# Flamingo block with a mixture of experts on one core: the first tile's down projection moved ahead of a step's first up group

## The chip, the cores and the metric

The kernel runs on one core of a Trainium2 chip. The metric is the device time of one execution in microseconds (us), the median of several runs. The page of the profile and all views of the trace come from one further execution, the profiled one, whose time is given beside them. TensorE is written PE there, its weight loads PEld, VectorE DVE, ScalarE ACT, GpSimd POOL, the DMA queue of SyncE SPq.

## The reference, cut to what matters

```python
# x: (4, 512, 512), 2048 tokens of 512 features
x = x + tanh(g_xattn[0]) * xattn(layernorm(x), ctx_512, W_k, b_k, ln_gamma, ln_beta)
x = x + tanh(g_ffn[0]) * ffn(layernorm(x), gate_weight, w_gate, w_up, w_down, sw_gate, sw_up, sw_down)

def ffn(x, ...):                       # T = 2048, H = 512
    scores = softmax(x @ gate_weight.T)            # 8 experts
    cw = the two largest scores of each token, normalised, else 0
    g = silu(x @ w_gate[e].T) * (x @ w_up[e].T)    # 8 routed experts of width 352
    y = sum over e of cw[:, e] * (g @ w_down[e].T)
    return y + (silu(x @ sw_gate.T) * (x @ sw_up.T)) @ sw_down.T    # shared MLP, width 704
```

The change touches the last line alone, the shared MLP: gate, up and down.

## The kernel before, in words

The 2048 tokens are 16 tiles of 128, taken as 8 pairs of two tiles. For each pair the kernel computes attention logits, x1 (the sum after attention), the normalised tokens, the routing to experts, and the shared MLP. The routed tokens are scattered to DRAM, and a last stage of 39 slot tiles (`slot_steps`) runs the routed experts over them. Wide values are held as two 16-bit halves, high and low, and each product is three matmuls (`PRODUCTS`): high by high, high by low, low by high. Meanwhile the experts' weights are loaded in 64 eighths, scaled and split into halves by ScalarE (`split_eighth`, line 661) and VectorE (`weight_low`, line 843).

Each engine has an order written out by hand: one queue of instructions, with waits on semaphores. `step(m)` exists once for every engine, for m = 0 to 6; pair 7 follows with an order of its own. In step m the shared MLP of pair m runs, beside the down projection of pair m - 1, the routing of both, and the attention of pairs m + 1 and m + 2.

The width of 704 is done in thirds of 256, 256 and 192 columns, counted U = 3m + k. For a third:
- TensorE makes the gates (`third_gate`, 24 matmuls of 256 columns, line 1335, into g_ps and xt_ps in turn) and then up (`third_up`, also 24 of line 1335, into u_ps; 12 for the last third). `third_up` waits on `hidden_ready`, as u_ps must have been read for the third before.
- ScalarE makes the tanh of the gates (`third_tanh`, line 673).
- VectorE multiplies gate and tanh (`third_gate`, lines 851 to 859), then multiplies by up (`third_hidden`, line 868 for the first two thirds, 871 for the last; it waits on `up_ready` and counts `hidden_ready`).
- ScalarE rounds the result to its high half (`third_high`, lines 683 to 687); GpSimd subtracts for the low half (`third_low_half`, lines 455 and 460, counting `hidden_low`); for the 64 columns left over in the last third VectorE does it (`half_low_half`, line 878, counting `half_low`).

`pair_down(m, t)` projects tile t of pair m back to 512 features: 4 chunks of 3 matmuls (line 1376), then a wait on `hidden_low` of the last third and on `half_low`, then 3 matmuls of the fifth chunk and 2 of the remainder (line 1394).

VectorE's `step(m)` begins, for m > 0, with the lines that set the order around the change:

```python
attention_add(n)
...
    third_gate(m, 0)
    half_low_half(m - 1)
    route_ranks(m - 1)
weight_low(i)
...
    attention_var(n)
    third_hidden(m, 0)
attention_norm(n)
```

So on VectorE the product that waits for `third_up(m, 0)` stands behind `half_low_half(m - 1)`, and `attention_norm` (line 969, which waits for GpSimd's root, line 477) and the rest of the step stand behind it. The step ends with `weight_low` of its last eighth. Further down in the same step VectorE chooses the experts (`route_choose`, lines 981 to 1000), whose counts TensorE's `router_ranks(m)` (lines 1324 and 1325) waits for, the last thing in TensorE's step. In step 0 VectorE also splits the shared weights (`shared_low`, lines 829 to 836), which the down of pair 0 waits for.

Of the kernel before, what the change touches and what calls it, by code (L numbers as in the profile page):

```python
# [49 lines left out]
def flamingo_block(nc, x, xT, ctxT, wkT, bk, gates, gamma, beta, gwT, ssrc, wsrc, out):  # L50
# [16 lines left out]
    with ctx:  # L67
# [1175 lines left out]
        def _(pe):  # L1243
# [8 lines left out]
            def prep_keys(b):  # L1252

                pe.wait_ge(kv_centred, b + 1)
                for c in range(HC):
                    mm = pe.transpose(prep_ps[b][:, c * P:(c + 1) * P], kv_t[:, b, c * P:(c + 1) * P], id32)
                mm.then_inc(kv_transposed, 1)

            def prep_xkv(b):

                pe.wait_ge(kv_keys_out, b + 1)
                pe.wait_ge(xt_loaded[b], 16)

                cols = slice(2 * P, I) if b == 0 else slice(0, I)
                for c in range(HC):
                    mm = pe.matmul(prep_ps[b][:, cols], kv_keys[b % 2][:, c, :], x_t[b][:, c, cols],
                                   start=(c == 0), stop=(c == HC - 1))
                mm.then_inc(xkv_ready, 1)
# [10 lines left out]
            def sims(n):  # L1279
                if n:  # L1280
                    pe.wait_ge(xkv_out, n // 2 + 1)
                else:
                    pe.wait_ge(columns_out, 1)
                for t in range(2):
                    if n:

                        pe.wait_ge(sims_left, 2 * n - 1 + t)
                    at = (2 * (n % 2) + t) * P
                    pe.matmul(sim_ps[:, t, :], xkv_t[:, n // 2, at:at + P], kv_t[:, n // 2, :], start=True, stop=True)\
                      .then_inc(sims_ready, 1)  # L1290

            def turn_tokens(n, t):

                pe.wait_ge(tokens_low, 2 * n + t + 1)
                ps = turn_ps[t] if n else first_turn_ps[t]
                if n > 1:
                    pe.wait_ge(rows_ready, 2 * n - 3 + t)
                elif n == 1:
                    pe.wait_ge(xkv_out, B)
                for h in range(2):  # L1300
                    for c in range(HC):
                        mm = pe.transpose(ps[:, h, c, :], halves(n, t)[:, c, h, :], id16[:, :])
                mm.then_inc(tokens_in_psum, 1)

            def router_logits(m):
                pe.wait_ge(tokens_turned, 2 * m + 2)
                if m == 0:
                    pe.wait_ge(router_split, 1)
                    pe.wait_ge(xkv_out, 1)
                else:  # L1310

                    pe.wait_ge(ranks_left, m)
                for t in range(2):
                    for c in range(HC):
                        for i, (a, b) in enumerate(PRODUCTS):
                            mm = pe.matmul(logits_ps[:, t * E:(t + 1) * E], ring[:, m % 2, t, a, c, :],
                                           router_hl[:, b, c, :],
                                           start=(c == 0 and i == 0), stop=(c == HC - 1 and i == 2))
                mm.then_inc(logits_ready, 1)

            def router_ranks(m):

                pe.wait_ge(counts_ready, m + 1)
                pe.matmul(ranks_ps, below[:, :], both[:, :, :].rearrange("p t e -> p (t e)"), start=True, stop=False)
                mm = pe.matmul(ranks_ps, ones[:, :], before[:, 2 * m:2 * m + 2, :].rearrange("p t e -> p (t e)"),
                               start=False, stop=True)
                if m == NPAIR - 1:
                    mm = pe.matmul(totals_ps, ones[:, :], before[:, 2 * NPAIR, :], start=True, stop=True)
                mm.then_inc(ranks_ready, 1)

            def pair_block(m, ps, at, stride):

                for c in range(HC):
                    for i, (a, b) in enumerate(PRODUCTS):
                        mm = pe.matmul(ps, ws[:, b, at + c * stride:at + c * stride + P], ring[:, m % 2, :, a, c, :],  # L1335
                                       start=(c == 0 and i == 0), stop=(c == HC - 1 and i == 2))
                return mm

            def third_gate(m, k):

                U = THIRDS * m + k
                if k == 0:
                    pe.wait_ge(tokens_turned, 2 * m + 2)
                if m == 0:

                    pe.wait_ge(shared_low_made, 2 * k + 2)
                    pe.wait_ge(xkv_out, 2)
                if U > 1:
                    pe.wait_ge(gate_left, U - 1)
                at, stride = (k * BLOCK, PAIR) if k < 2 else (LAST_GATE, P)  # L1350
                pair_block(m, gate_ps[U % 2][:, 0:PAIR], at, stride)
                at = at + P if k < 2 else LAST_MIX
                pair_block(m, gate_ps[U % 2][:, PAIR:2 * PAIR], at, stride).then_inc(gate_ready, 1)

            def third_up(m, k):

                U = THIRDS * m + k
                if m == 0:

                    pe.wait_ge(shared_low_made, 2 * k + 2)  # L1360
                    pe.wait_ge(xkv_out, 3)
                pe.wait_ge(hidden_ready, U)
                if k < 2:
                    at = k * BLOCK + HC * PAIR
                    pair_block(m, u_ps[:, 0:PAIR], at, PAIR)
                    pair_block(m, u_ps[:, PAIR:2 * PAIR], at + P, PAIR).then_inc(up_ready, 1)
                else:
                    pair_block(m, u_ps[:, 0:PAIR], LAST_UP, P).then_inc(up_ready, 1)

            def pair_down(m, t):  # L1370

                cols = slice(t * P, (t + 1) * P)

                def chunk(j, first):
                    for i, (a, b) in enumerate(PRODUCTS):
                        mm = pe.matmul(d_ps[:, t, :], hid_t[:, a * FULL + j, cols],  # L1376
                                       ws[:, b, SDOWN + j * H:SDOWN + (j + 1) * H], start=(first and i == 0), stop=False)

                pe.wait_ge(hidden_low, THIRDS * m + 2)
                if m == 0:  # L1380
                    pe.wait_ge(shared_low_made, SHARED_CHUNKS + 1)
                    pe.wait_ge(pad_cleared, 1)
                    pe.wait_ge(xkv_out, B)
                if m < NPAIR - 1:
                    pe.wait_ge(tokens_turned, 2 * m + 3 + t)
                else:
                    pe.wait_ge(rows_ready, 2 * m - 1 + t)
                for j in range(FULL - 1):
                    chunk(j, j == 0)
                pe.wait_ge(hidden_low, THIRDS * m + 3)  # L1390
                pe.wait_ge(half_low, m + 1)
                chunk(FULL - 1, False)
                for b in range(2):
                    mm = pe.matmul(d_ps[:, t, :], hid_t[:, 2 * FULL, cols],
                                   ws[:, b, SDOWN + FULL * H:SDOWN + (FULL + 1) * H], start=False, stop=(b == 1))
                mm.then_inc(down_ready, 1)

            def step(m):
                third_gate(m, 0)
                third_up(m, 0)  # L1400
                if m:
                    pair_down(m - 1, 0)
                    pair_down(m - 1, 1)
                else:
                    prep_keys(3)
                    sims(2)
                router_logits(m)
                if m == 0:
                    prep_xkv(3)
                third_gate(m, 1)  # L1410
                third_up(m, 1)
                turn_tokens(m + 1, 0)
                third_gate(m, 2)
                turn_tokens(m + 1, 1)
                if m + 3 < NPAIR:
                    sims(m + 3)
                third_up(m, 2)
                router_ranks(m)
# [29 lines left out]
            for m in range(NPAIR - 1):  # L1448
                step(m)
# [29 lines left out]
            m = NPAIR - 1  # L1479
# [98 lines left out]
```

## Time and profile before

| | us |
|---|---|
| median of 3 runs | 501.59 |
| lowest and highest | 500.37, 501.96 |
| the profiled execution | 500.54 |
| its span, first to last instruction | 498.6 |
| TensorE matmuls busy | 462.7 |
| VectorE busy | 348.9 |
| ScalarE busy | 182.3 |
| GpSimd busy | 184.1 |

The span is what the trace shows; the profiled execution's own time is 1.9 us more. Times in the rows are us from the span's start. Up to about 60 us the inputs are prepared and step 0 runs; steps 1 to 6 reach to about 221 us, pair 7 to about 252 us, and the slot stage fills the rest. A matmul's end is modelled in the trace, so a group of 24 shows some 0.16 us more than the distance to the start of the next.

### The profile page before, as it was taken

The numbers are of one execution on the slowest core, as the hardware profiler recorded it, in microseconds if no ns is written. First come the engines' busy times: TensorE is split into PE (matmuls) and PEld (weight loads), VectorE is DVE, ScalarE is ACT, GpSimd is POOL, SyncE is SP. The second block draws the span as 40 slices with busy tenths as digits, with TensorE's granted clock in tenths as the row PEclk, the third lists the DMA queues.
The fourth block names the chain that finished last, engine by engine and source line by source line (L and its number), as shares of the span: only waits on it lengthen the run. The fifth ranks groups of instructions, "written<-read, shape, count | busy, mean of one in ns | idle before, by whom it ended". The sixth has DMA issues, their size and how long they took to land.

```text
span 498.6 us, 11953 instructions
## 1 busy us (share of the span) xinstructions
PE 462.7 (93%) x3364; PEld 303.4 (61%) x3365; DVE 348.9 (70%) x786; ACT 182.3 (37%) x370; POOL 184.1 (37%) x184
## 2 busy tenths in 40 slices
PE   6989789898989898999979999999999999999991
PEld 5556548575766666696636566556666666566650
DVE  2579799898989899898965556665565666555540
ACT  2686646475665564654421111111111111111110
POOL 2011317161533425265302334433433444344342
PEclk9999999999999999999989999999999999999996
DMA  7992247585858665578754544455564455555533
GB/s 242 414 407 89 88 151 239 167 274 178 268 167 277 206 212 175 176 226 280 223 144 68 86 85 86 85 90 97 88 107 87 85 86 88 92 98 98 95 44 43
DMA packets 59134, 77.43 MB, mean 155 GB/s; under 512 B 12000, under 2 KB 32096, under 8 KB 58592
## 3 DMA queue, kind: packets, MB, share of 16 engines
q1 hardware_dynamic: 50928, 58.17, 38.1%
q0 software_dynamic: 8176, 18.88, 20.1%
q8 instruction: 17, 0.28, 0.2%
q14 instruction: 13, 0.11, 0.1%
HBM read 47.06 MB, written 29.96 MB: 154 GB/s over the span
## 4 chain that ended last, share of the span: by engine, by line
PE 56%; DVE 27%; issue 5%; ACT 4%; POOL 4%; DMA 2%; POOLq 0%; DVEq 0%; ACTq 0%
PE d_ps L1471 15%; PE g_ps L1454 14%; PE u_ps L1454 14%; DVE wr L843 5%; PE d_ps L1376 3%; PE sim_ps L1462 3%; POOL slots_d L491 2%; DVE wr L952 2%; DVE mask L993 2%; PE g_ps L1335 2%; PE u_ps L1335 2%; DVE stats_x L959 2%; DVE wr L938 2%; DVE wr L931 2%; DVE stats_x L907 1%
## 5 line engine op out<-in xcount | busy, mean ns | idle before, releaser
L546 POOL DMA_INDIRECT out<-rows,meta x39 | 60.7, 1558 | 70.1 <-DMA out<-rows,meta 37.4
L1454 PE MATMUL u_ps<-wr,slots_t 128*128 x468 | 83.5, 316 | 0.0
L1471 PE MATMUL d_ps<-wr,stage 128*128 x351 | 82.1, 380 | 0.3 <-DVE stage L894 0.3
L1454 PE MATMUL g_ps<-wr,slots_t 128*128 x468 | 76.9, 315 | 3.0 <-issue 2.0
L1235 DVE TENSOR_SCALAR rows<-d_ps,meta,ffn_gate 128x512 f32<-128x512 f32 x39 | 31.6, 810 | 53.9 <-PE d_ps L1471 37.0
L1454 PEld LDWEIGHTS g_ps<-wr,slots_t 128*128 128x128 f16 x468 | 45.5, 98 | 33.5 <-issue 8.6
L1335 PE MATMUL u_ps<-ring,ws 128*128 128x256 f16 x480 | 56.4, 273 | 7.5 <-DVE act_h L871 7.4
L466 POOL TENSOR_TENSOR stage<-act_h,stage 128x352 f16<-128x352 f32 x39 | 32.9, 843 | 81.8 <-ACT stage L697 81.8
L697 ACT ACTIVATE stage<-act_h 128x352 f16<-128x352 f32 x39 | 19.4, 496 | 114.5 <-DVE act_h L888 114.5
L1454 PEld LDWEIGHTS u_ps<-wr,slots_t 128*128 128x128 f16 x468 | 44.7, 99 | 21.0
L1335 PEld LDWEIGHTS u_ps<-ring,ws 128*128 128x128 f16 x480 | 46.3, 98 | 17.1 <-DVE act_h L871 8.8
L1471 PEld LDWEIGHTS d_ps<-wr,stage 128*128 128x128 f16 x351 | 34.3, 98 | 36.5 <-issue 0.4
L1376 PE MATMUL d_ps<-ws,hid_t 128*128 128x512 f16 x240 | 54.7, 379 | 0.3 <-POOL hid_t L460 0.3
L843 DVE SCALAR_TENSOR_TENSOR wr<-stage,wr 128x544 f16<-128x544 f32 x64 | 47.3, 755 | 9.9 <-ACT wr L661 9.7
L894 DVE COPY stage<-sim_ps 128x768 f16<-128x768 f16 x39 | 21.7, 558 | 39.8 <-PE sim_ps L1462 35.5
L1173 DVE STREAM_TRANSPOSE slots_t<-ring 128x1024 f16<-128x1024 f16 x39 | 48.2, 1235 | 1.1 <-DMA ring<-slots_d 1.1
L695 ACT ACTIVATE act_h<-g_ps 128x352 f32<-128x352 f32 x39 | 18.1, 463 | 78.9 <-PE g_ps L1454 78.9
L661 ACT ACTIVATE wr<-stage 128x544 f16<-128x544 f32 x64 | 39.3, 647 | 12.9 <-DMA stage<-wsrc 12.9
L491 POOL DMA_INDIRECT slots_d<-wr,slot_of x32 | 34.0, 1061 | 20.6 <-DVE wr L1026 14.2
L1376 PEld LDWEIGHTS d_ps<-ws,hid_t 128*128 128x128 f16 x240 | 23.2, 98 | 27.1 <-POOL hid_t L460 0.8
L1335 PE MATMUL g_ps<-ring,ws 128*128 128x256 f16 x288 | 35.1, 281 | 0.2 <-ACT ring L624 0.2
L1335 PE MATMUL xt_ps<-ring,ws 128*128 128x256 f16 x288 | 33.4, 273 | 0.0
(196 smaller groups left out, 611.8 us busy)
## 6 DMA issues: line engine op xcount, KB each, us to landing
stage<-wsrc SPq DMA_DIRECT2D x64, 272.0 KB, 3.4
ring<-slots_d SPq DMA_DIRECT2D x156, 64.0 KB, 2.9
wr<-ssrc SPq DMA_DIRECT2D x4, 1088.0 KB, 18.1
wr<-xT SPq DMA_DIRECT2D x4, 1024.0 KB, 12.7
wr<-x SPq DMA_DIRECT2D x8, 512.0 KB, 5.7
x_d<-wr SPq DMA_DIRECT2D x16, 256.0 KB, 4.5
rows<-x_d SPq DMA_DIRECT2D x16, 256.0 KB, 4.3
out<-rows SPq DMA_DIRECT2D x16, 256.0 KB, 3.3
```

What stands on the lines that cost most here:

```text
L466: pool.tensor_tensor(act_hl[:, p, 1, 0:F], act_h[:, p, 0:F], act_hl[:, p, 0, 0:F], ALU.subtract)\
L491: pool.indirect_dma_start(out=slots_d, out_offset=bass.IndirectOffsetOnAxis(slot_of[:, m, c, t:t + 1], 0), in_=slot_rows(m, fp32)[:, t, :] ...
L546: pool.indirect_dma_start(out=out, out_offset=bass.IndirectOffsetOnAxis(meta[:, 1 - r, 0:1].bitcast(i32), 0), in_=rows[:, 1 - r, :], in_of ...
L661: act.activation(wr[:, e, 0, u * CHUNK:(u + 1) * CHUNK], stage[:, i % STAGES, :], ACT.Copy, scale=WSCALE)\
L843: dve.scalar_tensor_tensor(w[:, 1, :], stage[:, i % STAGES, :], WSCALE, w[:, 0, :], ALU.mult, ALU.subtract).then_inc(eighth_low, 1)
L894: dve.tensor_copy(act_t[:, p, :, :, :], ht_v).then_inc(hidden_left, 1)
L1173: dve.transpose(slots_t[:, r, :, :, :].rearrange("p s c (b j) -> p b (s c) j", b=Q), grouped[:, r, :].rearrange("p (b k j) -> p b k j", b= ...
L1235: dve.tensor_scalar(rows[:, 1 - r, :], d_ps[:, 1 - r, :], w, ffn_gate[:, 0:1], ALU.mult, ALU.mult)\
L1335: mm = pe.matmul(ps, ws[:, b, at + c * stride:at + c * stride + P], ring[:, m % 2, :, a, c, :], start=(c == 0 and i == 0), stop=(c == HC - ...
L1376: mm = pe.matmul(d_ps[:, t, :], hid_t[:, a * FULL + j, cols], ws[:, b, SDOWN + j * H:SDOWN + (j + 1) * H], start=(first and i == 0), stop= ...
L1454: mm = pe.matmul(ps[:, 0:F], xs[:, a, c, :], w[:, b, at + c * F:at + (c + 1) * F], start=(c == 0 and i == 0), stop=(c == HC - 1 and i == 2))
L1471: mm = pe.matmul(d_ps[:, p, :], act_t[:, p, a, c, :], w[:, b, DOWN + c * H:DOWN + (c + 1) * H], start=(c == 0 and i == 0), stop=(c == FC - ...
```

## The change

In TensorE's `step(m)` for m > 0, the down projection of tile 0 of the preceding pair is issued between the first gates and the first up group; before, it came behind the up group. The down of tile 1 stays where it was. The other engines' orders, pair 7's order and all instructions are the same.

```diff
             def step(m):
                 third_gate(m, 0)
+                if m:
+                    pair_down(m - 1, 0)
                 third_up(m, 0)
                 if m:
-                    pair_down(m - 1, 0)
                     pair_down(m - 1, 1)
                 else:
                     prep_keys(3)
```

## Rows read from the trace of the kernel before

**Rows 1.** The page: busy time of each engine; the chain's shares by engine

```profile
PE 462.7 (93%) x3364; PEld 303.4 (61%) x3365; DVE 348.9 (70%) x786; ACT 182.3 (37%) x370; POOL 184.1 (37%) x184
...
PE 56%; DVE 27%; issue 5%; ACT 4%; POOL 4%; DMA 2%; POOLq 0%; DVEq 0%; ACTq 0%
```

**Rows 2.** Chain of waits, 45 to 240 us: start, length, engine and line

```profile
123.23 0.42 DVE hid_t L878
...
196.66 4.34 PE g_ps L1335 x24
...
234.93 2.63 PE g_ps L1335 x24
```

**Rows 3.** Timeline of TensorE in step 3: start, length, line, count, idle before

```profile
114.64 2.78 PE L1335 MATMUL xt_ps<-ring,ws 128*128 128x256 f16 x24
118.79 2.80 PE L1335 MATMUL u_ps<-ring,ws 128*128 128x256 f16 x24 [1.36 <-DVE act_h L871]
121.42 3.40 PE L1376 MATMUL d_ps<-ws,hid_t 128*128 128x512 f16 x15
...
125.09 3.40 PE L1376 MATMUL d_ps<-ws,hid_t 128*128 128x512 f16 x15
...
139.88 1.47 PE L1335 MATMUL u_ps<-ring,ws 128*128 128x256 f16 x12
```

**Rows 4.** Timeline of VectorE in step 3

```profile
118.31 0.42 DVE L871 SCALAR_TENSOR_TENSOR act_h<-act_h,u_ps 128x256 f32<-128x256 f32 x1
...
122.52 0.68 DVE L851 SCALAR_TENSOR_TENSOR act_h<-act_h,xt_ps 128x512 f32<-128x512 f32 x1
123.23 0.42 DVE L878 TENSOR_TENSOR hid_t<-act_h,hid_t 64x256 f16<-64x256 f32 x1
...
126.08 0.69 DVE L868 SCALAR_TENSOR_TENSOR act_h<-act_h,u_ps 128x512 f32<-128x512 f32 x1
127.00 0.16 DVE L969 SCALAR_TENSOR_TENSOR x_shift<-moments_x,x_r 128x2 f32<-128x2 f32 x1 [0.23 <-POOL x_r L477]
...
141.63 0.17 DVE L1000 TENSOR_TENSOR before<-before,both 128x8 f16<-128x8 f16 x1
```

**Rows 5.** Waits of TensorE, 64 to 200 us: total, times, longest

```profile
PE u_ps L1335 <- DVE act_h L871: 7.4, 5, 1.9
```

**Rows 6.** Timeline of GpSimd in step 3

```profile
112.58 1.17 POOL L455 TENSOR_TENSOR hid_t<-act_h,hid_t 128x512 f16<-128x512 f32 x1
119.56 0.67 POOL L460 TENSOR_TENSOR hid_t<-act_h,hid_t 128x256 f16<-128x256 f32 x1 [5.82 <-ACT hid_t L687]
```

**Rows 7.** Timeline of VectorE in step 1 (three rows) and step 6

```profile
65.39 0.67 DVE L836 SCALAR_TENSOR_TENSOR ws<-wr,ws 64x512 f16<-64x512 f32 x1
...
69.60 0.42 DVE L878 TENSOR_TENSOR hid_t<-act_h,hid_t 64x256 f16<-64x256 f32 x1
...
72.45 0.69 DVE L868 SCALAR_TENSOR_TENSOR act_h<-act_h,u_ps 128x512 f32<-128x512 f32 x1
...
208.00 0.69 DVE L868 SCALAR_TENSOR_TENSOR act_h<-act_h,u_ps 128x512 f32<-128x512 f32 x1
```

**Rows 8.** Timeline of TensorE: step 1, around step 6, first slot tile

```profile
64.86 2.79 PE L1335 MATMUL u_ps<-ring,ws 128*128 128x256 f16 x24 [1.94 <-DVE act_h L871]
...
196.45 0.18 PE L1324 MATMUL misc<-both,slots_t 128*128 128x16 f16 x1 [1.99 <-DVE before L1000]
...
196.56 4.45 PE L1335 MATMUL g_ps<-ring,ws 128*128 128x256 f16 x24
...
210.80 0.75 PE L1316 MATMUL misc<-router_hl,ring 128*128 128x8 f16 x24
...
253.97 2.60 PE L1454 MATMUL g_ps<-wr,slots_t 128*128 x12 [2.03 <-issue]
```

**Rows 9.** Windows: busy time of PE, PEld, DVE, ACT, POOL; granted clock; DMA

```profile
198.00:199.00 1.00, 1.00 (x7) 0.69 (x6) 0.96 (x5) 0.51 (x1) 0.00 (x0) 0.50 0.82 185
...
256.00:257.00 1.00, 1.00 (x5) 0.50 (x4) 0.49 (x1) 0.34 (x1) 0.00 (x0) 0.50 0.17 30
```

## Prediction

> **What bounds the kernel now.** I read the page first. Its busy times make TensorE look like the bound, and its chain gives TensorE 56% and VectorE 27% [rows 1]. Both are averages over stages, and the change touches one stage only: steps 1 to 6 of the shared MLP, about 60 to 221 us. So the second view is the chain of waits in order of time. Over steps 1 to 5 it runs from one VectorE operation to the next, with pieces of ScalarE and GpSimd; the half-width subtraction of line 878, at 123.23 us in step 3, is itself a piece of it, and between 62 and 196 us no piece is a matmul. From 196.66 us, the first gates of step 6, it stays on TensorE to about 237 us [rows 2]. The reader is to see that a microsecond added to VectorE in steps 1 to 5 arrives at the end, and so does one added to TensorE from step 6 on; a microsecond saved on TensorE before step 6 is worth nothing.
>
> Third come the timelines of TensorE and VectorE side by side in step 3, which steps 2 to 5 repeat [rows 3, 4]. TensorE does the first gates from 114.64 us, then waits 1.36 us for the previous pair's last hidden product (line 871), does up from 118.79 and down from 121.42. That wait is the idle time which the change means to fill. TensorE waited there 5 times, 7.4 us in all [rows 5].
>
> **What the change moves.** No instruction is added or removed; 17 matmuls of `pair_down(m - 1, 0)` are moved ahead of the 24 of `third_up(m, 0)`, six times. No DMA and no queue but TensorE's is touched. The waits inside the moved block come forward with it. Those at its head are met early: `hidden_low` of the first two thirds ends at 113.75 us on GpSimd [rows 6], before the gates are done. The waits ahead of its last chunk are not: `hidden_low` of the last third (GpSimd, 119.56 + 0.67 = 120.23 us [rows 6]) and `half_low` (VectorE line 878, 123.23 + 0.42 = 123.65 us [rows 4]). Today the down begins at 121.42, needs 12 matmuls before it asks for them, and finds both done: it costs nothing, by a margin of 0.4 us (121.42 + 2.59 = 124.01 against 123.65). That cover is what the change takes away.
>
> **Step 3 worked out.** Down takes 125.09 - 121.42 = 3.67 us for 17 matmuls, 0.216 us each: 2.59 for the 12 of the first four chunks, 1.08 for the last five [rows 3]. Gates and up take 121.42 - 118.79 = 2.63 each.
> - The gates end at 114.64 + 2.63 = 117.27; the 12 matmuls run at once and end at 119.86. So the wait of 1.36 is filled.
> - TensorE then waits for `half_low`: 123.65, plus 0.06 for the hand-over (line 871 ends at 118.73 and TensorE starts at 118.79 [rows 3, 4]) is 123.71. The new wait is 3.85 us. Behind it on TensorE stand the up group and all the rest of the step.
> - Five matmuls and the up group: 123.71 + 1.08 + 2.63 = 127.42. VectorE sees `up_ready` 0.19 later (a last matmul ends 0.16 after the next could start, 2.79 against 2.63, and some 0.03 of hand-over): 127.61.
> - VectorE wants to start `third_hidden(m, 0)` (line 868) at 126.08 [rows 4]. It now waits 1.53 us, and this is its own, critical queue. Put as a loop: from the end of line 878 to line 868 VectorE has 126.08 - 123.65 = 2.43 us of other work, while TensorE needs 0.06 + 1.08 + 2.63 + 0.19 = 3.96. The order of VectorE is fixed, so nothing from behind line 868 can fill the hole.
> - Given back: VectorE's wait of 0.23 for GpSimd before line 969 [rows 4] falls into the new hole.
>
> So each step is longer by 1.53 - 0.23 = 1.30 us. Does TensorE become the bound elsewhere? From the start of down to the end of the last up group it takes 139.88 - 121.42 = 18.46, less the 3.67 moved away, plus 1.31 for that half-size group: 16.10 us; VectorE takes 141.80 - 126.08 - 0.23 = 15.49 from line 868 to the routing counts (line 1000) that TensorE's ranks wait for [rows 3, 4]. TensorE comes 0.36 to the ranks after them, which only shortens its next wait from 3.85 to about 3.5. ScalarE's tanh and its copies of the transposes follow TensorE's groups, which move against line 868 by a few tenths of a microsecond, less than those results lie ready today. The weight loads hang on VectorE's line 843 and move with it.
>
> Step 1 ends the same way by another road: before pair 0's down may start, `shared_low_made` must have counted the last split of the shared weights (line 836, 65.39 + 0.67 = 66.06 us), so TensorE waits first from 64.86 - 1.94 = 62.9 to 66.1, then again from 66.1 + 2.59 = 68.7 to line 878's end at 70.02; VectorE's line 868 goes from 72.45 to 70.02 + 3.96 = 73.98, again 1.53 [rows 7, 8].
>
> The sum at full clock: line 868 of step 6 comes 6 x 1.53 - 5 x 0.23 = 8.03 us late. From there TensorE is the path: up ends at 208.00 + 8.03 - 0.19 = 215.84 [rows 7], one down of 3.67 remains, 219.51 against 210.80 today [rows 8]: **8.7 us**. Behind it the order is unchanged.
>
> **The clock.** This price is the uncertain one. After two stalls of 1.99 and 2.03 us the granted clock went to 1.2 GHz (0.50) shortly after TensorE resumed [rows 8, 9], and 24 matmuls took 4.45 us in place of 2.78: a loss of 1.67 [rows 8]. After the stall of 1.94 us in step 1 the 24 matmuls took 2.79, no loss [rows 8]. The new stalls of 3.5 us and more are longer than all of these, and their slow stretch would lie on the five matmuls and the up group, which are the path. Ends: 0 and 1.67 for each of six steps; a gain has no mechanism, as the clock in these groups is full today (2.4 GHz). I take 1.3, near the upper end because the stall is longer than both that were followed by a fall, below it because part of the slow stretch may pass while TensorE still waits: 6 x 1.3 = 7.8 us. The Trainium skill, "TensorE: Matmul & The Clock Gate", section "HAM oscillation — how this bites in real kernels", describes a loop in which a wait in every tile throttles the clock anew each time. By that rule all six steps pay in full, 6 x 1.67 = 10.0, and the time would be 500.54 + 8.7 + 10.0 = 519.2; two of the three stalls cited here agree with it and the one of 1.94 us doesn't.
>
> **The sum** is 8.7 + 7.8 = 16.5 us, made against the profiled execution, 500.54 us: 517.0. That execution lies 1.05 under the median of the runs (501.59); I put the prediction half-way, at **517.5 us**.
>
> **Rivals.**
> - A: the stall comes, but the clock holds. For it: the stall of 1.94 us that cost nothing. Against it: all new stalls are nearly twice as long. 500.54 + 8.7 = 509.2.
> - B: the clock stays low over the whole way from the stall to the end of up, and its 1.08 + 2.63 = 3.7 us double in each step: 8.7 + 6 x 3.7 = 30.9, or 531.4. For it: short bursts between long stalls. Against it: in [rows 8] the 24 matmuls lost 1.67 us on 2.78, not all of it, and behind every new stall TensorE has over 16 us of work.
> - C, not slower: `half_low` comes early enough. Its place is line 878 on VectorE; the point from which it decides is 3.96 - 2.43 = 1.53 us earlier than now against line 868. Then VectorE loses nothing and keeps the 0.23 at line 969: 6 x 0.23 = 1.4, 499.1 us. Even with all of TensorE's 7.4 us of waits filled there is no more to gain, as no matmul is on the path there. Against it: in VectorE's order line 878 stands behind the gate product of line 851 with no idle time between [rows 4], and nothing in the change moves either.
>
> **Chances and range.** The forecast (the stall, and a clock that falls in most steps) has 0.80, A 0.10, B 0.06, C 0.04, of which 0.01 goes to faster by over 0.3% (about what a measurement of this kernel can tell from no change) and 0.03 to within it. The forecast's own range is also the range given: at the low end the fastest run before, 500.37, plus 8.7, plus a third of the clock's price (3.3) is 512.4, taken as 512.0; at the high end the slowest, 501.96, plus 8.7 and 10.0 is 520.7, taken as 520.6. A, B and C, 0.20 together, lie outside. Slower has 0.96.
>
> **What would show it.** In the profile after, TensorE's wait for line 871 ahead of up is gone; in its place the fifth chunk of the down (line 1376) waits some 3.5 us for line 878, about six times. VectorE's line 868 waits for TensorE's up (line 1335) 1.5 us or more in each step, the wait before line 969 is gone, and steps of 27.3 us become 28.6 to 30.3. The granted clock shows 0.50 just behind most stalls, with the up group at 4 us and more. The slot stage from 254 us on keeps its length. I am wrong if line 868 doesn't wait, or if line 878 is not what releases the down; wrong only in size if the clock holds at full in most steps, or stays low past the up group.

## The result, and the profile after

The changed kernel takes 519.95 us (median of 4 runs, 517.72 to 524.97) against 501.77 for the kernel before in the same comparison: 3.7% slower, ratio 1.0366 with a 95% interval of 1.0307 to 1.0425. The forecast was 517.5 in a range of 512.0 to 520.6. The profiled execution took 524.97 us, 24.4 more than the profiled one of before. Ratios, here and below, leave out executions over 1.5% slower than the fastest of their kernel.

Where the time went is read by stretches of TensorE's timeline. What is called the stage here runs from the gates of step 1 to the router matmuls behind the downs of step 6 (line 1316). It took 150.66 us before (60.14 to 210.80) and takes 164.74 now (61.49 to 226.23): 14.1 us. The rest of the 24.4: 1.35 us ahead of step 1, all of it within the first 9 us, where among others the first 40 warm-up matmuls took 4.45 us and not 3.74 (4.27 in a run further down in which TensorE's order is that of before, so this is not the change); 0.9 between the stage and the first slot; 8.0 in the slot stage, 239.5 us from the first gates to the last down instead of 231.5. A slot stage some 8 us longer is met in single executions of either kernel, as three runs further down show, so it isn't counted as the change's here; in another profile of the changed kernel (517.46 us) it is 230.7 and the stage 165.1.

The timeline of TensorE after, in steps 1, 2, 3 and 6 (start, length, line, count, idle time before):

```profile
61.49 2.78 PE L1335 MATMUL xt_ps<-ring,ws 128*128 128x256 f16 x24
67.52 4.80 PE L1376 MATMUL d_ps<-ws,hid_t 128*128 128x512 f16 x15 [3.24 <-issue]
...
99.25 0.81 PE L1376 MATMUL d_ps<-ws,hid_t 128*128 128x512 f16 x3 [2.51 <-DVE hid_t L878]
99.89 0.59 PE L1394 MATMUL d_ps<-ws,hid_t 128*128 128x512 f16 x2
100.32 2.78 PE L1335 MATMUL u_ps<-ring,ws 128*128 128x256 f16 x24
...
119.10 2.78 PE L1335 MATMUL xt_ps<-ring,ws 128*128 128x256 f16 x24
121.72 2.75 PE L1376 MATMUL d_ps<-ws,hid_t 128*128 128x512 f16 x12
127.90 1.18 PE L1376 MATMUL d_ps<-ws,hid_t 128*128 128x512 f16 x3 [3.42 <-DVE hid_t L878]
128.87 1.06 PE L1394 MATMUL d_ps<-ws,hid_t 128*128 128x512 f16 x2
129.72 3.71 PE L1335 MATMUL u_ps<-ring,ws 128*128 128x256 f16 x24
...
218.86 0.81 PE L1376 MATMUL d_ps<-ws,hid_t 128*128 128x512 f16 x3 [3.79 <-DVE hid_t L878]
...
219.94 2.78 PE L1335 MATMUL u_ps<-ring,ws 128*128 128x256 f16 x24
...
226.23 0.75 PE L1316 MATMUL misc<-router_hl,ring 128*128 128x8 f16 x24
```

In step 3, the one of [rows 3], the wait of 1.36 us ahead of up is gone: the 12 matmuls start as soon as the gates leave the array. In its place the fifth chunk waits 3.42 us for line 878, and up starts 10.6 us after the gates where it started 4.15 after. Step 1 has its wait at the head of the down (3.24 us). The row names no releaser, but line 836, the last split of the shared weights that pair 0's down waits for, ends at 66.74 + 0.67 = 67.41 us, 0.11 before the down starts, and the distance is 0.09 to 0.11 in every run whose step 1 has the changed order.

The same on VectorE, line 868 in steps 1 to 6, with two more rows of step 1 and two of step 3:

```profile
66.74 0.67 DVE L836 SCALAR_TENSOR_TENSOR ws<-wr,ws 64x512 f16<-64x512 f32 x1
...
70.94 0.42 DVE L878 TENSOR_TENSOR hid_t<-act_h,hid_t 64x256 f16<-64x256 f32 x1
...
75.48 0.69 DVE L868 SCALAR_TENSOR_TENSOR act_h<-act_h,u_ps 128x512 f32<-128x512 f32 x1 [1.59 <-PE u_ps L1335]
...
103.21 0.69 DVE L868 SCALAR_TENSOR_TENSOR act_h<-act_h,u_ps 128x512 f32<-128x512 f32 x1 [1.59 <-PE u_ps L1335]
...
127.33 0.42 DVE L878 TENSOR_TENSOR hid_t<-act_h,hid_t 64x256 f16<-64x256 f32 x1
...
133.54 0.69 DVE L868 SCALAR_TENSOR_TENSOR act_h<-act_h,u_ps 128x512 f32<-128x512 f32 x1 [3.27 <-PE u_ps L1335]
134.15 0.15 DVE L969 SCALAR_TENSOR_TENSOR x_shift<-moments_x,x_r 128x2 f32<-128x2 f32 x1
...
163.88 0.69 DVE L868 SCALAR_TENSOR_TENSOR act_h<-act_h,u_ps 128x512 f32<-128x512 f32 x1 [3.26 <-PE u_ps L1335]
...
194.19 0.69 DVE L868 SCALAR_TENSOR_TENSOR act_h<-act_h,u_ps 128x512 f32<-128x512 f32 x1 [3.26 <-PE u_ps L1335]
...
222.83 0.69 DVE L868 SCALAR_TENSOR_TENSOR act_h<-act_h,u_ps 128x512 f32<-128x512 f32 x1 [1.59 <-PE u_ps L1335]
```

Line 868 had no idle time ahead of it in any step before [rows 4, 7]. Now it waits for TensorE in all six: three times 1.59 us and three times 1.67 or 1.68 more. The wait of 0.23 ahead of line 969 is gone. The waits add up to 14.6 us, and 14.6 less 5 x 0.23, plus some 0.6 by which the routers come later behind line 868 of step 6 (3.4 us after its start, 2.8 before), is the 14.1 of the stage.

The windows show what the longer ones are (busy time of PE, PEld, DVE, ACT, POOL; granted clock; DMA share and GB/s):

```profile
128.00:129.00 1.00, 1.00 (x4) 0.38 (x3) 1.00 (x2) 0.57 (x1) 0.00 (x0) 0.60 1.04 393
129.00:130.00 1.00, 1.00 (x5) 0.39 (x4) 0.97 (x4) 0.00 (x0) 0.00 (x0) 0.50 1.02 345
130.00:131.00 1.00, 1.00 (x6) 0.70 (x5) 0.24 (x3) 0.00 (x0) 0.65 (x1) 0.50 0.76 258
131.00:132.00 1.00, 1.00 (x8) 0.79 (x7) 0.00 (x0) 0.00 (x0) 0.07 (x1) 0.69 1.06 400
```

Just behind the stall of step 3 the clock is at 1.2 GHz (0.50), as behind the two stalls of [rows 8, 9]. The five matmuls and the up group take 1.7 us longer, all of it on the way to line 868. Behind the stall of step 6, the longest, up takes 2.78: no loss.

### The profile page after: what moved, and what is told of

It is laid out like the page before. It is cut to its first block, busy times and chain, and to the rows that moved or that the text cites. A ratio compares the mean times of both kernels' runs of the same rounds, so it can differ in the third digit from the quotient of the medians.

```text
span 523.1 us, 11953 instructions
## 1 busy us (share of the span) xinstructions
PE 471.4 (90%) x3364; PEld 305.1 (58%) x3365; DVE 350.2 (67%) x786; ACT 183.5 (35%) x370; POOL 183.5 (35%) x184
## 4 chain that ended last, share of the span: by engine, by line
PE 59%; DVE 24%; issue 6%; ACT 4%; POOL 3%; DMA 2%; POOLq 0%; DVEq 0%; ACTq 0%
PE g_ps L1455 14%; PE d_ps L1472 14%; PE u_ps L1455 14%; PE u_ps L1335 5%; DVE wr L843 5%; PE d_ps L1376 4%; PE sim_ps L1463 2%; DVE mask L993 2%; DVE wr L952 2%; POOL slots_d L491 2%; DVE wr L938 2%; DVE act_h L868 2%; DVE wr L931 2%; PE xt_ps L1335 1%; PE g_ps L1335 1%
## 5 line engine op out<-in xcount | busy, mean ns | idle before, releaser
L1376 PE MATMUL d_ps<-ws,hid_t 128*128 128x512 f16 x240 | 57.2, 387 | 20.5 <-DVE hid_t L878 16.6
L1455 PEld LDWEIGHTS g_ps<-wr,slots_t 128*128 128x128 f16 x468 | 44.3, 98 | 42.7 <-issue 21.5
L1335 PE MATMUL u_ps<-ring,ws 128*128 128x256 f16 x480 | 60.2, 284 | 0.3 <-DVE act_h L871 0.3
L1335 PEld LDWEIGHTS u_ps<-ring,ws 128*128 128x128 f16 x480 | 48.9, 102 | 12.4 <-issue 4.0
L491 POOL DMA_INDIRECT slots_d<-wr,slot_of x32 | 33.5, 1046 | 22.9 <-DVE wr L1026 16.5
L1335 PE MATMUL g_ps<-ring,ws 128*128 128x256 f16 x288 | 33.4, 273 | 0.2 <-ACT ring L624 0.2
## 6 DMA issues: line engine op xcount, KB each, us to landing
wr<-x SPq DMA_DIRECT2D x8, 512.0 KB, 5.0
```

The lines of the kernel that those rows point to most:

```text
L491: pool.indirect_dma_start(out=slots_d, out_offset=bass.IndirectOffsetOnAxis(slot_of[:, m, c, t:t + 1], 0), in_=slot_rows(m, fp32)[:, t, :] ...
L1455: mm = pe.matmul(ps[:, 0:F], xs[:, a, c, :], w[:, b, at + c * F:at + (c + 1) * F], start=(c == 0 and i == 0), stop=(c == HC - 1 and i == 2))
```

## The experiments

**The changed kernel twice more, and the kernel before once more.** No edit. These runs are for the size of the result and for the slot stage.

> The changed kernel once more. In its first profile the stage was 164.7 us (three waits of line 868 of 1.59, three of 3.27), and the slot stage, from the first to the last down of the slots, was about 8 us longer than before, with 12 short waits of TensorE at the head of every second slot. Theory: the stage is 159.4 plus 1.7 for each step in which the clock falls, so 159.4 to 169.6, and the long slot stage is a matter of the execution: it comes shorter this time, down to that of before. Rival (the change itself lengthens the slot stage): again 8 us longer with the same short waits.

> The changed kernel a third time, for the slot stage (first gates to last down of the slots): 231.5 us before and 230 to 231.5 in seven of the variants, but 239.5 and 243.3 in the two profiles of the changed kernel. Theory (a state of single executions, not the change): most executions lie at 515 to 521 us, which is a stage of 159.4 to 167 us with a slot stage of 231.5, and a profile of one of them shows a slot stage of 230 to 232. Rival (the changed order brings it about): every profile shows 238 or more, and most executions lie at 523 or more.

> The kernel before once more, beside the changed one on the same chip. Theory: executions at 500 to 504 us, with a few at 510 or more in which the slot stage is long though nothing was changed; the stage from step 1's gates to step 6's router is 150.7 within 0.3 again. Rival (before never has the long slot stage): no execution over 506.

Measured: after_again 520.75 to 532.65 us in four executions (ratio 1.0358, 1.0316 to 1.04), after_more 517.16 to 519.94 in six, before_again 500.63 to 511.08 in thirteen, with a median of 502.45. Stage and slot stage: 166.4 and 243.3 us in the second profile of the changed kernel, 165.1 and 230.7 in the third, 150.6 and 240.7 in the second profile of the kernel before. So after_again's expectation on the slot stage missed, and only after_more and before_again decided: the unchanged kernel has the long slot stage too, the changed one has the usual one too. Whether the change makes the long one more frequent is not shown. In the long ones TensorE has short waits at the head of about every second slot, in both kernels the same row. This is the list of its waits in the slots, of before_again:

```profile
PE g_ps L1454 <- issue: 7.2, 15, 2.5
```

and of the first profile after:

```profile
PE g_ps L1455 <- issue: 6.7, 13, 2.1
```

What starts them stays open. The cost of the change is best taken from after_more, whose profile has the usual slot stage and whose six executions lie closest together: median 517.33, ratio 1.0323 (1.0297 to 1.0349).

**The new wait taken away.** VectorE's subtraction of line 878 goes to the head of its step, the change stays:

```diff
 # VectorE, step(m)
+                if m:
+                    half_low_half(m - 1)
                 attention_add(n)
...
                     third_gate(m, 0)
-                    half_low_half(m - 1)
                     route_ranks(m - 1)
```

> The changed kernel, but with VectorE's half_low_half(m - 1) moved to the head of its step, ahead of the x1 sum. The stage meant below runs from step 1's gates to the router matmuls behind the downs of step 6: 150.7 us in the profile before, 164.7 in the profile after. Theory (the new wait for half_low is the whole cause): TensorE's wait in the down shrinks to some 0.4 us, line 868 on VectorE no longer waits for up, the stage is back at 150.7 within 0.7, and the time is within 0.3% of before. Rival (the order on TensorE costs by itself): the stage stays at 159 or more, the time 1.5% or more above before.

Measured: 504.4 us, ratio 1.003 (0.9992 to 1.0068), stage 153.3. The waits of VectorE from 60 to 226 us hold line 868 once instead of six times:

```profile
DVE act_h L868 <- PE u_ps L1336: 3.1, 1, 3.1
```

That one is step 1, which the expectation had overlooked, so the stage missed it by 2: its down waits for line 836, not for line 878, and the 15 matmuls behind that wait took 6.31 us in place of 3.40. So 2.9 of the 3.10 us are the low clock. In steps 3 to 6 TensorE's wait in the down was 1.40 us, not the 0.4 expected, since line 878 now stands right behind the `weight_low` that waits for ScalarE; it costs VectorE nothing. So up follows at once and in time. The next run leaves step 1 as it was before:

```diff
 # TensorE, step(m), beside the edit above
-                if m:
+                if m > 1:
                     pair_down(m - 1, 0)
                 third_up(m, 0)
                 if m:
+                    if m == 1:
+                        pair_down(m - 1, 0)
                     pair_down(m - 1, 1)
```

> As half_low_early, but step 1 keeps the order of before. half_low_early's stage was 153.3 us, 2.7 over before, and its only wait of line 868 (3.10 us) lay in step 1, where the down waits at its head for the split of the shared weights (line 836) and then ran at a fallen clock. Theory (only these two waits, line 836 in step 1 and half_low in steps 2 to 6, cost anything): no wait of line 868 is left in steps 1 to 5, the stage is 150.2 to 150.8, the time within 0.3% of before. Rival (the order costs something in each step beside the waits): the stage is above 152.

Measured: 501.17 us, ratio 0.9995 (0.9974 to 1.0016), stage 150.5, no wait of line 868. With the two waits gone, five of six steps run the changed order at the old speed, and no faster. The order of TensorE costs nothing by itself.

**The first step alone.** The changed order in step 1, the old one in steps 2 to 6:

```diff
 # TensorE, step(m)
-                if m:
+                if m == 1:
                     pair_down(m - 1, 0)
                 third_up(m, 0)
                 if m:
+                    if m > 1:
+                        pair_down(m - 1, 0)
                     pair_down(m - 1, 1)
```

> The changed order in step 1 alone, steps 2 to 6 as before. Theory: VectorE's line 868 waits once, by 1.6 us, or by 3.1 if the clock stays low over the whole down; less 0.23 given back at line 969, the stage is 152.0 or 153.5. Rival (step 1 costs nothing by itself): 150.7.

Measured: 504.43 us, ratio 1.0047 (1.0017 to 1.0076), stage 153.3. TensorE in step 1:

```profile
61.15 2.78 PE L1335 MATMUL xt_ps<-ring,ws 128*128 128x256 f16 x24
67.17 6.21 PE L1376 MATMUL d_ps<-ws,hid_t 128*128 128x512 f16 x15 [3.24 <-issue]
73.21 0.59 PE L1394 MATMUL d_ps<-ws,hid_t 128*128 128x512 f16 x2
73.64 2.78 PE L1335 MATMUL u_ps<-ring,ws 128*128 128x256 f16 x24
```

The 15 matmuls, 3.4 us at full clock, took 6.21: here the clock was low through nearly the whole down. Line 868 waited 3.00 us.

**TensorE's idle time filled without the new wait.** Only the 12 matmuls go ahead; the last five stay behind up:

```diff
 # TensorE, step(m); "head" ends and "tail" begins ahead of the wait for the last third
                 if m:
-                    pair_down(m - 1, 0)
+                    pair_down(m - 1, 0, "head")
                 third_up(m, 0)
                 if m:
+                    pair_down(m - 1, 0, "tail")
                     pair_down(m - 1, 1)
```

> Only the four chunks of the down that need nothing from half_low (12 matmuls) go ahead of up; the last five matmuls stay behind up. TensorE's old wait for line 871 is filled and no early wait for half_low arises. Theory (before step 6 TensorE's idle time is worth nothing): that wait is gone, the stage is 150.7 within 0.7, the time within 0.3% of before. Rival (the idle time of 7.4 us is worth its length once it is filled): the stage is 143.3, the time about 494.

Measured: 503.5 us, ratio 1.0016 (0.9983 to 1.0049), stage 150.2. TensorE in step 3:

```profile
116.76 2.78 PE L1335 MATMUL xt_ps<-ring,ws 128*128 128x256 f16 x24
119.38 2.75 PE L1376 MATMUL d_ps<-ws,hid_t 128*128 128x512 f16 x12
121.97 2.78 PE L1335 MATMUL u_ps<-ring,ws 128*128 128x256 f16 x24
125.31 0.81 PE L1376 MATMUL d_ps<-ws,hid_t 128*128 128x512 f16 x3 [0.56 <-DVE hid_t L878]
```

The idle time ahead of up is filled, as the change meant to, and the stage is 0.5 us shorter, not 7.4. TensorE's waits have only moved: from 60 to 226 us they add up to 11.5 us before (7.4 ahead of up and 4.1 for line 1000) and to 11.7 here (4.1 for line 878, 4.1 for line 1000, 3.2 at the head of step 1's down, 0.3 for line 868). This is the strongest row against the idea behind the change: the idle time was TensorE waiting for the engine that bounds these steps. The edit isn't quite free of a new wait, as step 1's down still waits for line 836: its 12 matmuls took 4.26 us in place of 2.75, and line 868 waited 0.63 us once.

**The wait made longer.** With filling matmuls in the stall, to keep the clock out of it, line 878 goes two operations later on VectorE:

```diff
 # VectorE, step(m), beside stall_filled's edit with (0, 11, 15, 15, 15, 15)
                     third_gate(m, 0)
-                    half_low_half(m - 1)
                     route_ranks(m - 1)
                 weight_low(i)
+                if m:
+                    half_low_half(m - 1)
```

> The kernel of stall_filled (stage 161.1 us, line 868 waiting 1.60 us in each of steps 2 to 6) with half_low_half(m - 1) put two VectorE operations later, behind route_ranks and one weight_low (0.10 + 0.63 us), and three more filling matmuls for each stall. The amount of VectorE's work ahead of line 868 is the same. Theory (line 868 starts 3.96 us after half_low ends, whatever else is done meanwhile): its wait grows by 0.73 to 2.3 us in steps 2 to 6, the stage by 5 x 0.73 = 3.7 to 164.8 (163.3 if step 1 falls out as in the profile after). Rival (the wait is set by the gates, the tanh or the amount of matmuls): 161 as before.

Measured: 517.71 us (two runs), stage 164.0. VectorE in step 3:

```profile
130.68 0.42 DVE L878 TENSOR_TENSOR hid_t<-act_h,hid_t 64x256 f16<-64x256 f32 x1
...
135.21 0.69 DVE L868 SCALAR_TENSOR_TENSOR act_h<-act_h,u_ps 128x512 f32<-128x512 f32 x1 [2.31 <-PE u_ps L1336]
```

From the end of line 878 (131.10) to the start of line 868 it is 4.11 us, close to the 3.96 of the loop, though VectorE has less work left between the two; the wait grew from 1.60 to 2.31 us in each of steps 2 to 6. The stage grew by 2.9 us and not 3.7, as step 1, where line 878 stands later too, waited 2.31 in place of 3.10. The price of the change follows the place of line 878 on VectorE.

**The clock taken out.** Matmuls whose results nobody reads run in the new stall:

```diff
 # TensorE, pair_down, ahead of the wait for the last third; fill is 0, 8, 12, 12, 12, 12 in steps 1 to 6
+                if fill:
+                    U = THIRDS * (m + 1)
+                    pe.wait_ge(gate_left, U)
+                    for _ in range(fill):
+                        pe.matmul(gate_ps[(U + 1) % 2], id16[:, :], ws[:, 0, 0:2 * PAIR], start=True, stop=True)
                 pe.wait_ge(hidden_low, THIRDS * m + 3)
```

> The changed kernel with idle-time matmuls (8 in step 2, 12 in steps 3 to 6, 512 columns, results unused) put into the new wait. Theory (wait 1.53 us per step, and apart from it a clock that falls because TensorE sat idle): line 868 still waits 1.5 to 1.6 us in each of the six steps, the granted clock stays 1.00 behind the waits of steps 2 to 6, no up group takes over 2.9 us, the stage is 150.7 + 8.7 = 159.4. Rival (the slow matmuls have another cause than the idle time): three or so up groups of 3.7 to 4.5 us again, the stage about 164.7.

Measured: 512.51 us, ratio 1.0193 (1.0164 to 1.0222), four runs within 1.3 us; stage 161.1. TensorE in step 3:

```profile
123.04 2.75 PE L1376 MATMUL d_ps<-ws,hid_t 128*128 128x512 f16 x12
125.63 2.75 PE L1394 MATMUL g_ps<-ws,id 128*128 128x512 f16 x12
129.20 0.81 PE L1376 MATMUL d_ps<-ws,hid_t 128*128 128x512 f16 x3 [0.81 <-DVE hid_t L878]
...
130.27 2.78 PE L1335 MATMUL u_ps<-ring,ws 128*128 128x256 f16 x24
```

With 56 more matmuls the kernel is about 5 us faster than the changed one (517.33 in after_more; the two were not run in the same comparison, but the stage says the same, 161.1 against 164.7 to 166.4). Every up group of steps 2 to 6 takes 2.78, line 868 waits 1.59 or 1.60 in these five; step 1, which has no filling, waited 3.10, and that is 1.5 of the 1.7 by which the stage missed 159.4. So some 9 us for the wait and 5.0 for the clock add up to the 14.1 measured in the first profile after.

**A step the chain pointed to.** The chain of before runs over VectorE, which waits 1.33 us for ScalarE at the end of each step. TensorE's order is that of before:

```diff
 # ScalarE, step(m), in the kernel before
                 exp_router(m)
-                third_high(m, 2)
                 split_eighth(i + c - 1)
+                third_high(m, 2)
```

> The kernel before, with ScalarE's last split_eighth of a step put ahead of third_high(m, 2). The chain of waits of before runs over VectorE, which waits 1.33 us at the end of each step for just this split (line 843 for line 661). If VectorE is what bounds steps 1 to 6, that wait shrinks by 0.8 us or more in six steps and the time falls by 4 to 6 us, to about 497; TensorE's order is untouched. If VectorE is not the bound, the time stays within 0.3% of before.

Measured: 500.22 us against 501.95, ratio 0.997 (0.9947 to 0.9993), stage 147.7. The waits of VectorE from 60 to 226 us:

```profile
DVE wr L843 <- ACT wr L661: 2.6, 5, 0.5
...
DVE act_h L868 <- PE u_ps L1335: 0.6, 1, 0.6
```

The wait went from 1.33 to 0.51 us in five steps, 4.1 in all, and the stage gave 3.0 of it. Line 949, two operations behind, took back some 1.4: the same instruction lasted 0.52 us in each of these five steps, 0.23 before; why stays open. The one wait of line 868 lies in step 6's second third, behind the end of the stage. The gain of 1.7 us in the time is less than the 4 to 6 expected and lies at the edge of the 0.3% set for no change, so it is the stage, in one profile, that speaks for VectorE. It moves an instruction of ScalarE, not of TensorE.

## Why the prediction was right, and where it missed

- **The bound of steps 1 to 6 is VectorE.** Shown: filling TensorE's idle time gave 0.5 us of 7.4 (four_chunks_ahead), shortening VectorE's wait gave 3.0 (act_swap_on_before).
- **The new wait is for line 878, and it is passed on to line 868.** Shown from both sides: taken away with step 1's wait, the cost is gone; put some 0.7 us later, line 868 waits 0.71 longer. Predicted 1.53 us a step, measured 1.59. The loop from line 878 to line 868 takes 4.11 us (99.10 to 103.21 in step 2) and not 3.96: the two hand-overs are 0.15 and 0.27 where 0.06 and 0.19 were put. Step 2's stall on TensorE was 2.51, not the 3.5 given for all, without a consequence for line 868.
- **The sum at full clock, 8.7 us.** stall_filled gives 10.5, of which 1.5 is the low clock of step 1: 9.0. The first profile after gives 14.1 - 5.0 = 9.1.
- **The clock's price was mis-sized**, the term of 1.3 us in each of six steps, 7.8 in all. Measured over the three profiles of the changed kernel as what line 868 waits beyond 1.59 us it is 5.0, 6.8 and 5.3 us: 1.67 or 1.68 a step, the upper end of the bounds (1.46 once, in step 2), but only in three or four steps of six, and up to 0.3 in step 1. The idea that part of the slow stretch passes within the stall held in step 1 alone to any extent; what failed was to count on a fall behind each stall. By the loop that the section "HAM oscillation — how this bites in real kernels" of the Trainium skill's page "TensorE: Matmul & The Clock Gate" describes, in which every tile starts throttled behind its wait, all six steps would have paid; the traces agree for eight of nine stalls of 3.4 us and don't for step 6's 3.79 in two of the three profiles.
- **Step 1** was predicted with a wait of 1.53 and an ordinary clock term. Its own first wait, for line 836, brought the clock down over the matmuls of the down and not of up. In the first profile after the granted clock was 0.50 from 67 to 70 us and full from 71, and line 878 ended at 71.36 only, so nearly all of the loss passed while TensorE would have waited anyway. Line 868 waited 1.59 to 1.87 us in the changed kernel, and 3.0 to 3.1 in three variants in which the 15 matmuls took 6.2 to 6.3 us.
- **The total.** 16.5 predicted; after_more's profile is 16.9 above that of before, 14.4 of it in the stage, 2.1 ahead of it and 0.4 behind it. So that the total came nearer than its terms is luck: the clock was taken too dear by some 2.5 us, and an execution's own spread ahead of the stage made up for it (2.1 us here, 2.4 in act_swap_on_before, whose TensorE has the old order). Rivals A (509.2), B (531.4) and C (499.1) are out. C's condition is the very edit of half_early_step1_old, and its outcome (nothing lost) came true there. The 1.4 us that C was to gain at line 969 did not come: it still waited 0.21 to 0.23 us for GpSimd in each step, as with no new wait of line 868 there is nothing for that wait to fall into.

## What to carry to other kernels

Before idle time of an engine is filled, ask in the chain of waits whether that engine is on the path; if it idles for the engine that bounds, the filled time is worth nothing. When a block is moved ahead, look at every wait inside it, not only at those at its head: here a wait five matmuls from the end was met with 0.4 us to spare and became 3.4 us, and everything queued behind it, up included, inherited it. Where a block has an early and a late operand, moving the early part alone keeps the margin.

## What the runs showed of the hardware

- The clock did not follow the length of a stall alone. Of the stalls of 3.40 to 3.45 us in steps 3 to 5, eight of nine in the three profiles were followed by a stretch at 1.2 GHz that cost 1.67 or 1.68 us, one was not (after_more, step 4, 3.44 us); of step 6's, of some 3.8 us, one of three; of step 2's, of 2.5 us, one of three, at 1.46.
- A stall of one length in one place was followed by a fall in some executions and not in others. Behind the stall of 1.93 or 1.94 us ahead of step 1's up the 24 matmuls took 2.79 in before and before_again, 4.46 in half_early_step1_old and 4.13 in act_swap_on_before. Behind the stall of 1.99 or 2.00 us ahead of step 6 the 24 matmuls took 4.45 in before and before_again, 2.78 in half_low_early, half_early_step1_old, only_step1 and four_chunks_ahead.
- Matmuls whose results nobody reads, put into five stalls, kept the clock at full behind them and made the stage shorter: 161.1 us against 164.7 to 166.4, though step 1, which had no filling, lost 1.5 us more there than in the first profile after.
